# Selections that read the numbers of places from PSUM, in a kernel of two message passes over a graph

### Which function is being tuned?

```python
# layer 0
msg = relu(x[src] + edge_attr)
agg = segment_sum(msg, dst)
h = x + (x + agg)
f = gelu(bn1(h) @ W1.T + b1) @ W2.T + b2
x1 = layernorm(x + bn2(h + f))
# layer 1
m = gelu((x1[src] + edge_attr) @ W1m + b1m) @ W2m + b2m
agg = segment_sum(m, dst) / maximum(degree, 1)
u = gelu(agg @ W1u + b1u) @ W2u + b2u
out = layernorm(x1 + layer_norm(x1 + u, gamma, beta))
```

### What does the change do?

The numbers of the places are copied to PSUM: for the first pass into the unused half of bank 7, for the second into bank 2. A selection compares its positions with this copy. As TensorE writes to the same banks, waits are added on both sides: between a selection and the third early product (first pass), and between a selection and the turn of sums (second pass). In the second pass a selection is made for the next group, at step 3 of a group, right behind the accumulation, which moves from step 1 to step 3 and to a group one later. The bias is kept as two rows, 0 and 32, of one tile of 33 rows, the rest zeros, and enters v by one matmul. The tables of steps for the last chunks and groups of the second pass are others.

```diff
-        bmu_hi, bmu_lo = (sb(n, [1, H2], F32R) for n in ("bmu_hi", "bmu_lo"))
+        bmu_sb = sb("bmu_sb", [LOW + 1, H2], F32R)
...
-                            pe.matmul(psum, bmu_lo[:, m], t.some[:, 0:w], start=False, stop=False)
-                            last = pe.matmul(psum, bmu_hi[:, m], t.some[:, 0:w], start=False, stop=True)
+                            last = pe.matmul(psum, bmu_sb[:, m], t.some[:, 0:w], start=False, stop=True)
...
+                if fast and a == AHEAD - 1:
+
+                    g = PER_ROUND * i + q
+                    pe.wait_ge(sel_made, min(g + 2, G) if known(g) else g + 2)
...
                 if first:
                     pe.wait_ge(acc_done, h)
+
+                    pe.wait_ge(sel_made, min(h + 3, 2 * G) if known(h) else h + 3)
...
+            dve.tensor_copy(bank[7][:, D:D + WIN], iota[:]).then_inc(places_put, 1)
+            dve.wait_ge(places_put, 1)
...
-            def select(s, positions):
-                return dve.tensor_tensor(sel[s][:, :, 0:WIN], iota[:].unsqueeze(1).broadcast_to([P, TILES, WIN]),
+            def select(first, s, positions):
+
+                places = bank[2][:, 0:WIN] if first else bank[7][:, D:D + WIN]
+                return dve.tensor_tensor(sel[s][:, :, 0:WIN], places.unsqueeze(1).broadcast_to([P, TILES, WIN]),
                                          positions.broadcast_to([P, TILES, WIN]), ALU.is_equal)
...
+                if first and not (known(g) and g < 3):
+                    dve.wait_ge(sum_turned, h - 2)
+                if not first and not (known(g) and g < 2):
+                    dve.wait_ge(z_kept, g - 1)
+                select(first, q % 2, rel[:, :, g:g + 1] if known(g) else rel[:, :, bass.ds(g, 1)]).then_inc(sel_made, 1)
...
-                if j == 0 and (not known(i) or PER_ROUND * i + q < G):
-                    selection(rel_u, G, i, q)
-                before = (i, 0) if q == 3 else (i - 1, q + 1)
-                if j == 1 and (not known(i) or 0 <= PER_ROUND * before[0] + before[1] < G - LAST_SUMS):
+                before = (i, q - 2) if q >= 2 else (i - 1, q - 2 + PER_ROUND)
+                if j == 3 and (not known(i) or 0 <= PER_ROUND * before[0] + before[1] < G - LAST_SUMS + 1):
                     accumulate_group(G, *before, KD)
+                after = (i, q + 1) if q + 1 < PER_ROUND else (i + 1, 0)
+                if j == 3 and (not known(i) or PER_ROUND * after[0] + after[1] < G):
+                    selection(rel_u, G, *after)
...
+                dve.tensor_copy(bank[2][:, 0:WIN], iota[:]).then_inc(places_put, 1)
+                dve.wait_ge(places_put, 2)
```

More of the change, by code:

```diff
@@ L30 @@
 ZBANKS = 4
+LOW = 32
 EPS = 1e-5
@@ L61 @@
 LAST_B = dict(
[L62 to L66, removed]
+    xa=(None, None, -9, 8, 4), xb=(None, -15, -9, 8, 4), q=(None, None, -8, -2, 1), v0=(None, -16, -5, 1, 11),
+    g0=(None, -16, -7, -3, 3), v1=(None, -13, -4, 1, 13), g=(None, -14, -5, 1, 4), w0=(None, -12, -1, 6, 18),
+    w1=(None, -11, 0, NO, NO), r=(None, -11, -2, 2, 5), dev0=(None, -7, NO, NO, NO), dev1=(None, -7, NO, NO, NO),
+    t=(-16, -6, 0, 3, 6), s=(-15, -4, 1, 3, 7), ss=(-13, -3, 1, 3, 11), nb=(NO, -1, 4, NO, NO),
+    o=(-6, -1, 10, NO, NO), rows=(NO, NO, NO, 18, 22), out=(-3, -3, 22, 22, 22))
 LAST_SUMS = 7
-COPIES = (None, -16, -14, -11, -6, -4, -1)
-TURNS = (-16, -14, -12, -8, -3, 0, 5)
-ADDITIONS = (-16, -14, -12, -9, -3, -2, 0)
+COPIES = (None, -16, -14, -10, -5, -4, 3)
+TURNS = (-16, -14, -12, -7, -1, 0, 6)
+ADDITIONS = (None, -14, -12, -8, -3, -2, 1)
 Tiles_a = namedtuple("Tiles_a", "xt h xc f g u x1 x1T y xa xb")
@@ L248, in build @@
         small_n = Small(st_n, mv_n, ve_n, rs_n, nt_n, nb_n)
-        some, some_x = sb("some", [1, CHUNK], F32R), sb("some_x", [1, left], F32R)
+        some, some_x = sb("some", [LOW + 1, CHUNK], F32R), sb("some_x", [LOW + 1, left], F32R)
         small_x = [Small(sb(f"st_x{e}", [P, 1, 6]), sb(f"mv_x{e}", [P, 2, 2]), sb(f"ve_x{e}", [P, 2]),
@@ L349, in build @@
         xt_x_in, w2u_in = sem("xt_x_in"), sem("w2u_in")
+        places_put = sem("places_put")
         xa_x_in, xb_x_in, x_dev = sems("xa_x_in", 3), sems("xb_x_in", 3), sems("x_dev", 2)
@@ L647, in keep_bias @@
                 act.wait_ge(w_fused, 2)
-                act.copy(bmu_hi[:], bank[2][0:1, :]).then_inc(w_kept, 1)
+                act.copy(bmu_sb[0:1, :], bank[2][0:1, :])
+                act.copy(bmu_sb[LOW:LOW + 1, :], bank[2][LOW:LOW + 1, :]).then_inc(w_kept, 1)
             def node_a(i, s):
@@ L877, in fuse_bias @@
                 for k in range(KD):
-                    pe.matmul(bank[2][0:1, :], vec("b2m", k), w1u_sb[:, k, :], start=(k == 0), stop=(k == KD - 1))
+                    pe.matmul(bank[2][0:LOW + 1, :], vec("b2m", k).broadcast_to([P, LOW + 1]), w1u_sb[:, k, :],
+                              start=(k == 0), stop=(k == KD - 1))
                 pe.matmul(bank[3][:, 0:D], ones[0:1, :], b2u_row[:].rearrange("a k p -> a (k p)"), start=True, stop=True
@@ L1004, in sum_all_windows, with ahead @@
                 pe.sem_inc(pair_summed, PAIRS)
-            def ahead(i, q, a):
+            def ahead(i, q, a, fast):
                 if a == 0:
@@ L1011, in ahead @@
                     pe.wait_ge(z_kept if a else z_kept0, PER_ROUND * i + q)
+                if a == AHEAD - 1 and known(i) and PER_ROUND * i + q < 1:
+                    pe.wait_ge(places_put, 1)
+                if fast and a == AHEAD - 1:
+                    g = PER_ROUND * i + q
+                    pe.wait_ge(sel_made, min(g + 2, G) if known(g) else g + 2)
                 for k in range(KD):
@@ L1073, in first_pass @@
                         if j < 3:
-                            ahead(i, q, (0, 2, 1)[j])
+                            ahead(i, q, (0, 2, 1)[j], True)
                     elif j != 1:
-                        ahead(i, q, max(j - 1, 0))
+                        ahead(i, q, max(j - 1, 0), True)
                     sums(i, s)
@@ L1105, in sums_general @@
                 for a in range(AHEAD):
-                    ahead(i, q, a)
+                    ahead(i, q, a, False)
                 pe.wait_ge(act_made, ROUND * i + PAIRS * (q + 1))
@@ L1172, in _ @@
             dve.memset(extent[:], 0.0)
+            dve.memset(bmu_sb[:].bitcast(F32), 0.0)
             link(dve.memset(ones[:], 1.0))
@@ L1236, in keep_rest @@
                 dve.wait_ge(w_kept, KD + 1)
-                dve.tensor_tensor(bmu_lo[:], bank[2][0:1, :], bmu_hi[:].bitcast(F32), ALU.subtract).then_inc(w_kept, 1)
+                low = bmu_sb[LOW:LOW + 1, :]
+                dve.tensor_tensor(low, bank[2][LOW:LOW + 1, :], low.bitcast(F32), ALU.subtract).then_inc(w_kept, 1)
                 dve.tensor_copy(vr_sb[:, len(VR), :], bank[3][:, 0:D]).then_inc(w_kept, 1)
-            def select(s, positions):
-                return dve.tensor_tensor(sel[s][:, :, 0:WIN], iota[:].unsqueeze(1).broadcast_to([P, TILES, WIN]),
+            def select(first, s, positions):
+                places = bank[2][:, 0:WIN] if first else bank[7][:, D:D + WIN]
+                return dve.tensor_tensor(sel[s][:, :, 0:WIN], places.unsqueeze(1).broadcast_to([P, TILES, WIN]),
                                          positions.broadcast_to([P, TILES, WIN]), ALU.is_equal)
@@ L1249, in selection @@
                 g = PER_ROUND * i + q
-                select(q % 2, rel[:, :, g:g + 1] if known(g) else rel[:, :, bass.ds(g, 1)]).then_inc(sel_made, 1)
+                if first and not (known(g) and g < 3):
[3 more added lines that the diff above has]
+                select(first, q % 2, rel[:, :, g:g + 1] if known(g) else rel[:, :, bass.ds(g, 1)]).then_inc(sel_made, 1)
             def accumulate(psum, w, rows, done):
@@ L1270, in all_windows @@
                     dve.wait_ge(acc_done, h)
+                if not first:
+                    dve.wait_ge(z_kept, g + 1)
                 dve.tensor_tensor(rel_k[:], rel[:, :, bass.ds(g, 1)].rearrange("p u a -> p (u a)"),
@@ L1275, in all_windows @@
                     dve.wait_ge(gen_rel, h * (NW + 1) + k + 1)
-                    select(0, rel_k[:].unsqueeze(2)).then_inc(gen_sel, 1)
+                    select(first, 0, rel_k[:].unsqueeze(2)).then_inc(gen_sel, 1)
                     dve.wait_ge(gen_sel, n + 1)
@@ L1435, in node_b @@
                     over_degree = acc[:, KD:KD + 1, nodes(c)]
-                    dve.tensor_scalar(t.some[:, 0:w], acc[0:1, KD, nodes(c)], 0.0, None, ALU.is_gt)
+                    dve.tensor_scalar(t.some[:, 0:w], acc[0:LOW + 1, KD, nodes(c)], 0.0, None, ALU.is_gt)
                     dve.tensor_tensor(t.q[:, :, 0:w], acc[:, 0:KD, nodes(c)],
@@ L1576, in _ @@
                 node_tiles_left()
+                selection(rel_u, G, 0, 0)
                 rounds(dve, second_pass, *LOOP_B, B_END)
```

### What does the profiler show before the change?

The page is one execution under the profiler, slowest core; times in us unless marked ns, Lnnn a source line. Parts: engine busy times, 40 slices in busy tenths (PEclk is TensorE's granted clock), DMA queues, the critical chain, the costliest instruction groups (busy, mean ns, idle before and its releaser), DMA issues.

```text
span 2206.6 us, 37708 instructions
## 1 busy us (share of the span) xinstructions
PE 1891.5 (86%) x9240; PEld 1547.0 (70%) x9240; DVE 1470.5 (67%) x3208; ACT 1312.9 (59%) x2691; POOL 1640.4 (74%) x1690
## 2 busy tenths in 40 slices
PE   4988888888888888888878899899989888889897
PEld 3766666666666666666667778777778777777776
DVE  4665665665665565665665777777777777777776
ACT  5766666665666565666545555655555565566553
POOL 7777777777777777777477777777777777777773
PEclk9999999999999999999989999999999999999998
DMA  8999999999999999999677777777777777777772
GB/s 258 344 321 296 306 297 295 312 299 307 308 303 302 304 292 304 309 295 302 221 215 216 213 226 230 219 220 229 225 220 220 226 223 219 225 221 227 226 220 81
DMA packets 347400, 567.06 MB, mean 257 GB/s; under 512 B 48120, under 2 KB 213620, under 8 KB 347332
## 3 DMA queue, kind: packets, MB, share of 16 engines
q1 hardware_dynamic: 267098, 347.29, 49.7%
q0 software_dynamic: 79872, 218.21, 32.3%
q10 hardware_dynamic: 362, 0.85, 0.1%
HBM read 499.67 MB, written 66.49 MB: 257 GB/s over the span
## 4 chain that ended last, share of the span: by engine, by line
POOL 47%; issue 17%; DMA 17%; PE 11%; DVE 4%; ACT 2%; DVEq 1%; ACTq 0%; POOLq 0%
POOL m_all L560 47%; DMA m_all<-in_x,src_p 8%; DMA m_all<-y_scratch,src_u 7%; PE bank L988 4%; PE bank L1046 2%; PE bank L1013 1%; DVE bank L1301 1%; ACT m_all L735 1%; DVE m_all L1289 1%; PE bank L885 1%; PE bank L958 1%; DMA win_i<-in_dst 1%; PE bank L1063 1%; PE bank L970 1%; DVE m_lo L1306 1%
## 5 line engine op out<-in xcount | busy, mean ns | idle before, releaser
L560 POOL DMA_INDIRECT m_all<-y_scratch,src_u x832 | 809.6, 973 | 258.6 <-issue 232.2
L560 POOL DMA_INDIRECT m_all<-in_x,src_p x816 | 806.7, 989 | 248.6 <-issue 229.7
L1046 PE MATMUL bank<-w1m_sb,e_all 128*128 128x256 f32 x2080 | 544.7, 403 | 87.8 <-DVE m_lo L1306 87.2
L988 PE MATMUL bank<-m_all,sel 128*128 128x257 f32 x1664 | 457.6, 399 | 154.3 <-ACT m_all L735 152.7
L1289 DVE TENSOR_TENSOR m_all<-bank,m_all 128x512 f32<-128x512 f32 x416 | 286.5, 691 | 332.3 <-DMA m_all<-in_x,src_p 302.0
L1046 PEld LDWEIGHTS bank<-w1m_sb,e_all 128*128 128x128 f32 x2080 | 390.0, 199 | 157.8 <-DVE m_lo L1306 77.2
L988 PEld LDWEIGHTS bank<-m_all,sel 128*128 128x128 f32 x1664 | 298.4, 192 | 283.0 <-ACT m_all L735 173.6
L735 ACT ACTIVATE m_all<-m_all 128x512 f32<-128x512 f32 x416 | 261.6, 629 | 373.4 <-DVE m_all L1289 372.6
L762 ACT ACTIVATE m_hi<-bank 128x512 fp32r<-128x512 f32 x416 | 248.3, 597 | 393.3 <-DVE bank L1301 385.6
L1301 DVE TENSOR_TENSOR bank<-bank,m_all 128x512 f32<-128x512 f32 x416 | 290.2, 697 | 244.1 <-DMA m_all<-y_scratch,src_u 214.3
L1013 PE MATMUL bank<-w1m_sb,ez 128*128 128x256 f32 x1248 | 329.1, 387 | 8.4 <-issue 7.4
(11 more groups left out here) (176 smaller groups left out, 1952.2 us busy)
## 6 DMA issues: line engine op xcount, KB each, us to landing
e_all<-in_edge SPq DMA_DIRECT2D x416, 256.0 KB, 5.1
e_all<-in_edgeT SPq DMA_DIRECT2D x208, 256.0 KB, 3.9
ez<-in_edgeT SPq DMA_DIRECT2D x104, 384.0 KB, 5.1
z_scratch<-zc SPq DMA_DIRECT2D x104, 384.0 KB, 6.0
e_all<-z_scratch SPq DMA_DIRECT2D x104, 256.0 KB, 4.9
e_all<-in_edgeT SPq DMA_DIRECT2D x104, 128.0 KB
e_all<-z_scratch SPq DMA_DIRECT2D x104, 128.0 KB
m_all<-y_scratch,src_u POOLq DMA_INDIRECT x832, 3.5
```

The lines of the kernel that those rows point to most:

```text
L560: pool.indirect_dma_start(out=m_sb[n % ROUND][:, t, :], out_offset=None, in_=table, in_offset=bass.IndirectOffsetOnAxis(ap=sources(g, u), ...
L988: return pe.matmul(psum[:, 0:D + 1], selection[:, u, :].bitcast(F32), m_all[:, slot, u % 2, 0:D + 1], start=(u == 0), stop=(u == TILES - 1 ...
L1046: last = pe.matmul(z_bank(s)[:, t * D:(t + 1) * D], eT_sb[s % ERING][:, k, t * P:(t + 1) * P], w1m_sb[:, k, :], start=(k == 0), stop=(k == ...
```

### How fast was the old version?

| quantity | value |
|---|---|
| median of 3 runs | 2203.88 us (2188.79 to 2209.76) |
| profiled execution | 2208.48 us, span 2206.6 us, granted clock 0.975 |
| PE / DVE / ACT / POOL busy | 86% / 67% / 59% / 74% of the span |
| DMA | 257 GB/s over the span |
| first gather of the second pass | at 1106.64 us |
| last gather begins | at 2168.57 us |

### Did it help?

The kernel now needs 1.6% less time.

| | before | after |
|---|---|---|
| median of 10 runs | 2204.52 us (2188.79 to 2209.76) | 2166.52 us (2163.23 to 2168.17) |
| ratio | | 0.9838, 95% interval 0.9818 to 0.9857 |
| profiled execution, span | 2208.48 us, 2206.6 us | 2167.71 us, 2165.9 us |

What follows compares the result with a forecast made beforehand. The prediction took GpSimd's gathers to bound both passes. It summed 2203.9 - 30 (gathers held by selections) - 2 (bias) = 2172 us, and predicted 2173 us with a range of 2157 to 2191.

Steps and rivals of the forecast that it cites:

- GpSimd sets the time of both passes: Both passes: 1,648 gathers follow each other without a break, filling 1,068 us of the second pass with 832 of them.
- a selection which reads the numbers of the places from PSUM leaves the gathers alone: Both passes: such a selection should behave as an addition reading PSUM, beside which a gather takes 0.95 us.
- The size of the gain: Gathers lose 23 us in the second pass, 36 in the first; selections' shares 60% and 45%, giving 14 + 16 = 30 us.
- This term: Both passes: the 30 us of gather loss put down to selections, expected to go straight into the span.
- a held gather lasts about until the selection's end: A gather beginning while an all-SBUF selection runs took 1.43 us, about until the selection had ended.
- The end, forecast 2 us shorter by the bias: Last three chunks: bias matmuls of 375 ns fall away four times a chunk, saving 2 us; tables counted as nothing.
- work of the other engines counts only in the last 38 us: After the last gather: only there does work taken from TensorE and VectorE count, as they mostly wait for gathered rows.
- The way to the other side: New waits: if VectorE and TensorE lost 0.3 us per group over 208 groups, about 2,234 us; slower by over 1%: 0.06.

### Why was the prediction right, and where a size was off?

The main cause: GpSimd's gathers follow each other without a break in both passes, and a gather that began while a selection (a comparison of VectorE) with both operands in SBUF was running was held until the selection had ended. With the places in PSUM none is held. In the timeline before the change 142 gathers had a selection running 0.12 us after they began, and 107 of them were held, that is, took over 0.967 us instead of 0.95; after it again 142 had, and none was held. The gathers became 24.4 us shorter in the first pass and 16.0 us in the second, 40.4 us in all, and the median fell by 38.0 us. With the places put back to SBUF alone, all else as changed, the kernel took 2202.2 us, as before the change (2204.5 us).

- That GpSimd sets the time of both passes: right. The pauses between gathers stayed at 0.30 us, and the two passes became shorter by what the gathers became (24.6 and 16.1 us), though VectorE and TensorE had as much to do (1486.6 and 1892.0 us busy, before 1470.5 and 1891.5).
- That a selection which reads the numbers of the places from PSUM leaves the gathers alone, as an addition with one operand in PSUM does: right. A second selection per group from PSUM, 163 us more of VectorE's time, took 2172.0 us with gathers of 959 and 955 ns. With that second selection from SBUF it took 2206.1 us. The kernel before shows the same in another instruction: VectorE adds a vector row in SBUF to nodes in PSUM and to nodes in SBUF, at the same shape and in 683 and 689 ns. Of 20 gathers with the first kind running 0.12 us after they began none was held, of 29 with the second 21.
- The size of the gain: too small. Over the 0.945 us that an undisturbed one takes, the prediction had the gathers lose 36 us in the first pass and 23 in the second, and put 45% and 60% of that down to selections, 30 us. Counted gather by gather it was 65% (23.5 of 36.2 us) and 75% (17.1 of 22.8 us), 40.6 us. The shares were estimates beside the selections' busy time, with no further working. Per us of busy time the longer instructions with two operands in SBUF cost more: in the first pass before the change selections of 0.82 us lost 0.28 us of gathers for each us busy, additions of a vector row to nodes in SBUF (0.69 us) 0.20, and the scale-and-add instructions of 0.40 to 0.66 us 0.05 to 0.11. Length alone doesn't make a hold: of 21 gathers with a reciprocal of 0.9 us, which has a single tensor input, running 0.12 us after they began none was held. Nor is a single input a safeguard: of 10 with a copy of zeros running 3 were. This term was 10.6 us too small, the whole gain only 7 (31 us forecast, 38.0 measured), in part by luck: the stretch between the passes grew by 3.3 us, which the prediction did not have.
- That a held gather lasts about until the selection's end: wrong. It ends 0.82 us behind that end: the gather of 1.43 us that the prediction read so has 0.13 us of its own, a wait of 0.48, and 0.82 of its own.
- The end, forecast 2 us shorter by the bias: the stretch behind the last gather went from 37.1 to 33.7 us. What the bias and the new tables each had in it was not separated. With the places back in SBUF it was 34.1 us, so it doesn't hang on the places.
- That work of the other engines counts only in the last 38 us: wrong. Between the passes GpSimd stands idle until they are done, and the prediction left that stretch out. It grew by 3.3 us, from 25.3 to 28.6. In the chain of waits the last rows of y, the table that the second pass gathers from, were made by four matmuls in 1.76 us where it had been 1.10 us, at a granted clock of 0.91 over the stretch (before 0.95); their store took 2.62 us where it had been 1.62 us; and the last addition of the first pass started 3.9 us behind the last gather's end (2.2 before), behind statistics of a node chunk. With the places put back to SBUF alone the stretch was 27.2 us, with a store of 3.57 us, while matmuls (1.11 us) and addition (2.2 us) were as before the change. No experiment was aimed at it, and the cause stays open.
- The way to the other side, that VectorE and TensorE would lose 0.3 us to each other per group by the new waits: it didn't come. VectorE stood idle for 2.8 us before the selections and accumulations of the second pass from 1140 to 2100 us, TensorE shows no wait for a selection, and no pause between two gathers of a pass was longer than before (at most 0.32 us).

The Trainium skill, SBUF — State Buffer, section "Who interferes with whom", has VectorE and GpSimd share a pair of SBUF ports and says that a VectorE instruction with two SBUF inputs contends with a GpSimd instruction that reads SBUF, and one with at most one SBUF input, outside certain modes, does not. The traces agree: of 142 gathers with a selection running 0.12 us after they began 107 were held with two inputs in SBUF, and none of 142 with one. The Trainium skill, SBUF — State Buffer, section "SBUF: two separate sides", has whichever of the two starts first take the pair for its whole instruction, while the other fully blocks. The traces agree for a gather behind a selection, but not for a selection behind a gather: one that let a gather go first took at most 0.89 us before the change instead of 0.82, and did not wait for the gather's 0.95 us. The measurement decides.

### What carries over to other kernels?

Where an engine that gathers without a pause sets the time, compare the mean of its instruction with the shortest: 973 and 989 ns against 945 ns were 59 us of 2205, on an engine with a busy share of 74% beside TensorE's 86%. Look at what the other engine was running as each stretched one began, and count the loss gather by gather, as busy time alone misjudged it here. Putting one of two SBUF operands of a long, frequent VectorE instruction into PSUM cost that instruction nothing here (819 and 823 ns) and freed the gathers.

### What did the runs show that was not expected?

- The moment counts, not the overlap. Of the 142 gathers that had a selection running 0.12 us after they began before the change, 35 were not held: 32 began between 0.12 us ahead of the selection's start and 0.03 us behind it, and three when it had at most 0.14 us left. Of the 107 that were held one began right at the start and all others between 0.04 and 0.66 us behind it, and in that range none escaped. In the closest of those that were not held the selection became a little longer instead. In the timeline of the kernel with the places in SBUF again:

```profile
1857.12 0.90 DVE L1261 TENSOR_TENSOR sel<-iota,rel_u 128x640 fp32r<-128x640 f32 x1
1857.16 0.95 POOL L565 DMA_INDIRECT m_all<-y_scratch,src_u  x1 [0.30 <-issue]
```

The selection takes 0.90 us instead of 0.82, and the gather its 0.95. It looks as if whichever reads first goes first and the gather reads only for a moment near its start; what it reads then was not tried.
- The kernels whose selections read SBUF vary more from run to run: 2188.8 to 2209.8 us before and 2199.4 to 2213.7 us with the second selection from SBUF, against 2163.2 to 2168.2 us after. It fits with holds that hang on where a selection happens to meet a gather; that this is the cause was not tried.
- The loss left in the kernel after, 18.4 us, lies for the most part (some 15 us) under other instructions with two SBUF inputs, above all the additions of a vector row to nodes in the first pass (5.6 us over 21 gathers). Some 2.6 us lie under instructions with one tensor input: copies, casts and operations with a constant.
